# Attention block: two PSUM banks for the products of the maxima, one for the front, the shift split after its transpose

### What is the reference?

```python
def _layernorm(x, axis=-1, eps=1e-05):
    ...
    return (x - m) / jnp.sqrt(v + eps)
...
        # attention, x is 16 x 256 x 256, NH, NOPE, ROPE, VD = (16, 128, 64, 128), QC, KVC = (192, 64)
        scale = (NOPE + ROPE) ** (-0.5)
        c_q = _rms(jnp.einsum('bsh,qh->bsq', x, w_q_down), q_norm_w)
        q_nope = jnp.einsum('bsq,dq->bsd', c_q, w_q_nope).reshape(B, S, NH, NOPE).transpose(0, 2, 1, 3)
        q_rope = jnp.einsum('bsq,dq->bsd', c_q, w_q_rope).reshape(B, S, NH, ROPE).transpose(0, 2, 1, 3)
        c_kv = _rms(jnp.einsum('bsh,ch->bsc', x, w_kv_down), kv_norm_w)
        k_rope = jnp.einsum('bsh,rh->bsr', x, w_k_rope)
        ...
        k_nope = jnp.einsum('bsc,dc->bsd', c_kv, w_k_nope).reshape(B, S, NH, NOPE).transpose(0, 2, 1, 3)
        v = jnp.einsum('bsc,dc->bsd', c_kv, w_v_up).reshape(B, S, NH, VD).transpose(0, 2, 1, 3)
        ...
        attn = jnp.einsum('bhqd,bhkd->bhqk', q, k) * scale
        attn = jax.nn.softmax(attn.astype(jnp.float32), axis=-1).astype(q.dtype)
        out = jnp.einsum('bhqk,bhkd->bhqd', attn, v)
        out = out.transpose(0, 2, 1, 3).reshape(B, S, NH * VD)
        return jnp.einsum('bsd,hd->bsh', out, w_o)
...
        # feed-forward, 256 -> 1024 -> 256, weights quantised to FP4 levels in blocks of 32
        x = mxfp4_matmul(inputs, q_up, s_up, BLOCK_SIZE) + up_bias
        x = jax.nn.gelu(x)
        x = mxfp4_matmul(x, q_dn, s_dn, BLOCK_SIZE) + down_bias
...
    x = x + _L0_attn_ref(_layernorm(x, axis=-1), ...)
    x = x + _L0_ffn_ref(_layernorm(x, axis=-1), ...)
```

### What was edited?

The two PSUM banks of the front become one, and the freed bank goes to the maxima: M and B alternate between two banks, so each waits for the bank's use two jobs ago and no longer for the one before. The shift was split by VectorE into a bfloat16 high and low part (128 x 8) before the transpose, and ScalarE then placed both as 8 rows. Now the float32 maxima are transposed, ScalarE copies them to 4 rows of bfloat16, and VectorE writes what is left over to 4 other rows (32 to 35). The constant term of the logits moves from row 32 to row 64. The job lists of all engines and the prologue are new; those of TensorE and ScalarE are shown, and those of VectorE, GpSimd and the DMA queue and the prologue are left out.

```diff
 PE_ORDER = [
-    ("S", 0, 0), ("M", 4, 0), ("S", 1, 0), ("PV", 15, -1), ("downA", 0, -2), ("down", 0, -2), ("~dnT", 0, 0),
-    ("~dnT", 1, 0), ("M", 5, 0), ("S", 2, 0), ("~dnT", 2, 0), ("xT", 0, 1), ("OT", 0, -1), ("PV", 0, 0),
-    ("M", 6, 0), ("D", 0, 1), ("S", 3, 0), ("OT", 1, -1), ("~dnT", 3, 0), ("M", 7, 0), ("D", 1, 1),
-    ("PV", 1, 0), ("PV", 2, 0), ("OT", 3, -1), ("B", 1, 0), ("S", 4, 0), ("~upB", 0, 0), ("~upB", 1, 0),
-    ("OT", 2, -1), ("~wo", 0, 0), ("KT", 0, 1), ("cT", 0, 1), ("~wo", 1, 0), ("M", 8, 0), ("PV", 3, 0),
-    ("S", 5, 0), ("projA", 0, -1), ("S", 6, 0), ("M", 9, 0), ("~n", 0, 0), ("PV", 4, 0), ("~wo", 2, 0),
-    ("~wo", 3, 0), ("Qr", 0, 1), ("M", 10, 0), ("PV", 5, 0), ("S", 7, 0), ("Qc", 0, 1), ("PV", 6, 0),
-    ("M", 11, 0), ("proj", 0, -1), ("B", 2, 0), ("~n", 1, 0), ("~wo", 4, 0), ("Qr", 1, 1), ("M", 12, 0),
-    ("PV", 7, 0), ("~wo", 5, 0), ("S", 8, 0), ("Qc", 1, 1), ("S", 9, 0), ("M", 13, 0), ("~n", 2, 0),
-    ("x2T", 0, -1), ("Qr", 2, 1), ("~wo", 6, 0), ("~wo", 7, 0), ("S", 10, 0), ("M", 14, 0), ("PV", 8, 0),
-    ("S", 11, 0), ("PV", 9, 0), ("M", 15, 0), ("up", 0, -1), ("PV", 10, 0), ("Qc", 2, 1), ("up", 1, -1),
-    ("PV", 11, 0), ("Qr", 3, 1), ("B", 3, 0), ("up", 2, -1), ("~dnB", 0, 0), ("S", 12, 0), ("M", 0, 1),
-    ("S", 13, 0), ("up", 3, -1), ("M", 1, 1), ("~n", 3, 0), ("M", 2, 1), ("Qc", 3, 1), ("M", 3, 1),
-    ("S", 14, 0), ("PV", 12, 0), ("S", 15, 0), ("PV", 13, 0), ("~mT", 3, 0), ("B", 0, 1), ("PV", 14, 0),
-    ("~mB", 3, 0), ("~dnB", 1, 0),
+    ("PV", 9, -1), ("B", 3, -1), ("up", 2, -2), ("~dnT", 0, 0), ("M", 0, 0), ("~dnT", 1, 0), ("S", 11, -1),
+    ("Qc", 2, 0), ("PV", 10, -1), ("M", 1, 0), ("S", 12, -1), ("M", 2, 0), ("~dnT", 2, 0), ("S", 13, -1),
+    ("M", 3, 0), ("up", 3, -2), ("PV", 11, -1), ("Qr", 3, 0), ("S", 14, -1), ("~dnT", 3, 0), ("B", 0, 0),
+    ("PV", 12, -1), ("M", 4, 0), ("PV", 13, -1), ("S", 15, -1), ("M", 5, 0), ("Qc", 3, 0), ("M", 6, 0),
+    ("~upB", 0, 0), ("S", 0, 0), ("PV", 14, -1), ("M", 7, 0), ("S", 1, 0), ("PV", 15, -1), ("downA", 0, -2),
+    ("B", 1, 0), ("xT", 0, 1), ("~upB", 1, 0), ("down", 0, -2), ("D", 0, 1), ("~wo", 0, 0), ("S", 2, 0),
+    ("OT", 0, -1), ("PV", 0, 0), ("M", 8, 0), ("S", 3, 0), ("~wo", 1, 0), ("~n", 0, 0), ("PV", 1, 0),
+    ("OT", 1, -1), ("D", 1, 1), ("S", 4, 0), ("OT", 3, -1), ("PV", 2, 0), ("M", 9, 0), ("~wo", 2, 0),
+    ("M", 10, 0), ("~wo", 3, 0), ("S", 5, 0), ("~n", 1, 0), ("OT", 2, -1), ("PV", 3, 0), ("~wo", 4, 0),
+    ("KT", 0, 1), ("S", 6, 0), ("projA", 0, -1), ("~wo", 5, 0), ("M", 11, 0), ("cT", 0, 1), ("~n", 2, 0),
+    ("proj", 0, -1), ("PV", 4, 0), ("B", 2, 0), ("~wo", 6, 0), ("Qr", 0, 1), ("S", 7, 0), ("~wo", 7, 0),
+    ("Qc", 0, 1), ("M", 12, 0), ("PV", 5, 0), ("PV", 6, 0), ("S", 8, 0), ("Qr", 1, 1), ("S", 9, 0),
+    ("M", 13, 0), ("x2T", 0, -1), ("~dnB", 0, 0), ("PV", 7, 0), ("M", 14, 0), ("Qc", 1, 1), ("up", 0, -1),
+    ("~n", 3, 0), ("M", 15, 0), ("~mT", 3, 0), ("~mB", 3, 0), ("S", 10, 0), ("up", 1, -1), ("PV", 8, 0),
+    ("~dnB", 1, 0), ("Qr", 2, 1),
 ]
 ACT_ORDER = [
-    ("~dnT", 0, 0), ("exp", 0, 0), ("hi", 0, 0), ("~dnT", 1, 0), ("exp", 1, 0), ("hi", 1, 0), ("exp", 2, 0),
-    ("xT", 0, 1), ("OT", 0, -1), ("~dnT", 2, 0), ("hi", 2, 0), ("D", 0, 1), ("~dnT", 3, 0), ("exp", 3, 0),
-    ("OT", 1, -1), ("D", 1, 1), ("OT", 3, -1), ("shift", 1, 0), ("hi", 3, 0), ("~upB", 0, 0), ("exp", 4, 0),
-    ("~upB", 1, 0), ("OT", 2, -1), ("hi", 4, 0), ("~wo", 0, 0), ("KT", 0, 1), ("cT", 0, 1), ("~wo", 1, 0),
-    ("exp", 5, 0), ("hi", 5, 0), ("exp", 6, 0), ("~n", 0, 0), ("~wo", 2, 0), ("~wo", 3, 0), ("hi", 6, 0),
-    ("Qr", 0, 1), ("exp", 7, 0), ("Qc", 0, 1), ("hi", 7, 0), ("~n", 1, 0), ("rhi", 0, 1), ("shift", 2, 0),
-    ("~wo", 4, 0), ("exp", 8, 0), ("~wo", 5, 0), ("Qr", 1, 1), ("Qc", 1, 1), ("~n", 2, 0), ("hi", 8, 0),
-    ("exp", 9, 0), ("~wo", 6, 0), ("hi", 9, 0), ("x2T", 0, -1), ("Qr", 2, 1), ("exp", 10, 0), ("rhi", 1, 1),
-    ("hi", 10, 0), ("exp", 11, 0), ("hi", 11, 0), ("up", 0, -1), ("~wo", 7, 0), ("Qc", 2, 1), ("rhi", 2, 1),
-    ("up", 1, -1), ("tanh", 0, -1), ("shift", 3, 0), ("up", 2, -1), ("~dnB", 0, 0), ("exp", 12, 0),
-    ("high", 0, -1), ("tanh", 1, -1), ("up", 3, -1), ("tanh", 2, -1), ("high", 1, -1), ("hi", 12, 0),
-    ("exp", 13, 0), ("tanh", 3, -1), ("~n", 3, 0), ("hi", 13, 0), ("Qr", 3, 1), ("high", 2, -1),
-    ("high", 3, -1), ("Qc", 3, 1), ("exp", 14, 0), ("hi", 14, 0), ("exp", 15, 0), ("~dnB", 1, 0), ("hi", 15, 0),
-    ("shift", 0, 1), ("rhi", 3, 1),
+    ("shift", 3, -1), ("Qr", 2, 0), ("~dnT", 0, 0), ("exp", 11, -1), ("up", 2, -2), ("hi", 11, -1),
+    ("~dnT", 1, 0), ("~dnT", 2, 0), ("tanh", 1, -2), ("exp", 12, -1), ("Qc", 2, 0), ("high", 0, -2),
+    ("hi", 12, -1), ("exp", 13, -1), ("up", 3, -2), ("rhi", 2, 0), ("hi", 13, -1), ("exp", 14, -1),
+    ("tanh", 2, -2), ("shift", 0, 0), ("high", 1, -2), ("hi", 14, -1), ("Qr", 3, 0), ("tanh", 3, -2),
+    ("exp", 15, -1), ("high", 2, -2), ("~dnT", 3, 0), ("~upB", 0, 0), ("hi", 15, -1), ("high", 3, -2),
+    ("Qc", 3, 0), ("xT", 0, 1), ("exp", 0, 0), ("hi", 0, 0), ("~upB", 1, 0), ("~wo", 0, 0), ("exp", 1, 0),
+    ("shift", 1, 0), ("rhi", 3, 0), ("hi", 1, 0), ("exp", 2, 0), ("OT", 0, -1), ("D", 0, 1), ("~wo", 1, 0),
+    ("hi", 2, 0), ("exp", 3, 0), ("OT", 1, -1), ("~n", 0, 0), ("hi", 3, 0), ("D", 1, 1), ("exp", 4, 0),
+    ("~wo", 2, 0), ("OT", 3, -1), ("~wo", 3, 0), ("hi", 4, 0), ("OT", 2, -1), ("exp", 5, 0), ("~n", 1, 0),
+    ("hi", 5, 0), ("~wo", 4, 0), ("KT", 0, 1), ("~wo", 5, 0), ("cT", 0, 1), ("~n", 2, 0), ("~wo", 6, 0),
+    ("exp", 6, 0), ("hi", 6, 0), ("Qr", 0, 1), ("shift", 2, 0), ("exp", 7, 0), ("Qc", 0, 1), ("hi", 7, 0),
+    ("~wo", 7, 0), ("exp", 8, 0), ("hi", 8, 0), ("Qr", 1, 1), ("rhi", 0, 1), ("~dnB", 0, 0), ("x2T", 0, -1),
+    ("exp", 9, 0), ("hi", 9, 0), ("Qc", 1, 1), ("~n", 3, 0), ("up", 0, -1), ("exp", 10, 0), ("up", 1, -1),
+    ("~dnB", 1, 0), ("tanh", 0, -1), ("rhi", 1, 1), ("hi", 10, 0),
 ]
...
 def run(order, task, prep_task):
 
+    mine = {(kind, k) for kind, k, d in order}
     for kind, k in PROLOGUE:
-        if (kind, k, 0) in order or (kind, k, 1) in order:
+        if (kind, k) in mine:
             task(Batch(0), (kind, k))
         elif kind not in TASKS:
             prep_task((kind, k))
...
         stage_c = [sb(f"stage_c{i}", [P, 2, 2, S], F16) for i in range(2)]
         stage_r = [sb(f"stage_r{i}", [P, 2, 2, S], F16) for i in range(2)]
         nmax = sb("nmax", [P, 2, QT, QUAD])
-        nsplit = sb("nsplit", [P, 2, QT, 2 * QUAD], BF16)
         rows = [sb(f"rows{i}", [P, S], BF16) for i in range(2)]
         pick = sb("pick", [P, QUAD, P], BF16)
         picked = sb("picked", [P, 2, QUAD])
...
 
         l_bank = [ps("bank_l0"), ps("bank_l1")]
         o_bank = ps("bank_o", 1024)
-        m_bank = ps("bank_m")
-        f_bank = [ps("bank_f0"), ps("bank_f1")]
+        m_bank = [ps("bank_m0"), ps("bank_m1")]
+        f_bank = ps("bank_f")
         b_bank = ps("bank_b")
-        s_rows = m_bank[0:2 * QUAD, 0:P].bitcast(BF16)
 
 
         ident_zeroed, ident_made, ident16_made = sem("ident_zeroed"), sem("ident_made"), sem("ident16_made")
...
         qc_moved = [sem(f"qc_moved{i}") for i in range(NQ)]
         qr_moved = [sem(f"qr_moved{i}") for i in range(NQ)]
         tops_ready, max_found = sem("tops_ready"), sem("max_found")
-        shift_high, shift_split, shift_turned, shift_placed = (
-            sem(n) for n in ("shift_high", "shift_split", "shift_turned", "shift_placed"))
+        shift_turned, shift_high, shift_placed = (
+            sem(n) for n in ("shift_turned", "shift_high", "shift_placed"))
         rows_zeroed, rows_set, pick_summed, picks_made, ones_set = (
             sem(n) for n in ("rows_zeroed", "rows_set", "pick_summed", "picks_made", "ones_set"))
         logits_ready, probs_ready = sem("logits_ready"), sem("probs_ready")
...
         prep = [(kind, k, "dve" if kind in ("ma", "mb", "mT", "mB") else "act") for kind, k in prep]
         prep_at = {(j[0], j[1]): i for i, j in enumerate(prep)}
         prep_at_max = {j[1]: i + 1 for i, j in enumerate(p for p in prep if p[0] == "mT")}
-        prep_banks = [l_bank[0], l_bank[1], o_bank[:, 0:512], o_bank[:, 512:1024], m_bank, b_bank]
+        prep_banks = [l_bank[0], l_bank[1], o_bank[:, 0:512], o_bank[:, 512:1024], m_bank[0], b_bank]
 
         def prep_bank(i):
             return prep_banks[i % 6] if i < early else b_bank
...
                 pe.wait_ge(prep_act if prep[before(i)][2] == "act" else prep_dve, prep_count(before(i)))
 
         def front_bank(n, j):
-            return f_bank[(NF * n.parity + FRONT.index(j)) % 2]
+            return f_bank
+
+        def tops_bank(j):
+            return m_bank[TOPS.index(j) % 2]
 
         def free_front(pe, n, j):
 
-            k = FRONT.index(j) - 2
+            k = FRONT.index(j) - 1
             m = n if k >= 0 else n.plus(-1)
             if m.const < 0:
                 return
...
```

(78 more changed lines are left out.)

### What did one profiled run look like?

The page is one execution under the profiler, slowest core; times in us unless marked ns, Lnnn a source line. Parts: engine busy times, 40 slices in busy tenths (PEclk is TensorE's granted clock), DMA queues, the critical chain, the costliest instruction groups (busy, mean ns, idle before and its releaser), DMA issues.

```text
span 1089.1 us, 25290 instructions
## 1 busy us (share of the span) xinstructions
PE 905.7 (83%) x9671; PEld 757.5 (70%) x9671; DVE 817.6 (75%) x1609; ACT 723.9 (66%) x1443; POOL 522.7 (48%) x680
## 2 busy tenths in 40 slices
PE   5347778989898989898989899898989898988654
PEld 4325566778696868686878778786968686867542
DVE  4885888787878787878787887878787878786522
ACT  3234465776768686859686867767686869594714
POOL 3045252646564555646364646465545546361101
PEclk9567898999999999999999999999999999999875
DMA  8112121121212111212121211212121112121000
GB/s 245 40 29 59 51 55 33 46 63 35 75 30 72 37 48 49 54 50 57 40 67 42 62 48 42 67 35 74 31 64 45 48 50 53 41 57 34 7 10 10
DMA packets 67158, 56.01 MB, mean 51 GB/s; under 512 B 15896, under 2 KB 65760, under 8 KB 67040
## 3 DMA queue, kind: packets, MB, share of 16 engines
q1 hardware_dynamic: 65856, 52.94, 18.6%
q10 hardware_dynamic: 1184, 1.48, 0.4%
HBM read 16.62 MB, written 4.19 MB: 19 GB/s over the span
## 4 chain that ended last, share of the span: by engine, by line
PE 50%; ACT 25%; issue 8%; POOL 8%; DVE 6%; DMA 2%; SPq 1%; POOLq 0%; ACTq 0%; DVEq 0%
PE bank_b L1148 14%; PE bank_l L1148 12%; PE bank_f L1148 8%; ACT quant L788 5%; PE bank_o L1148 5%; ACT bank_l L715 4%; ACT pt_hi L720 4%; PE bank_m L1337 3%; ACT quant L797 3%; PE bank_b L1285 3%; ACT late L803 3%; POOL rp L633 2%; POOL rp L638 2%; ACT rows L729 1%; ACT stage_c L767 1%
## 5 line engine op out<-in xcount | busy, mean ns | idle before, releaser
L715 ACT ACTIVATE bank_l<-bank_l,small 128x512 f32<-128x512 f32 x256 | 168.9, 660 | 169.8 <-PE bank_l L1148 169.6
L1026 DVE TENSOR_REDUCE nmax<-bank_m 128x2 f32<-128x512 f32 x256 | 175.4, 685 | 69.0 <-PE bank_m L1337 65.4
L830 DVE SCALAR_TENSOR_TENSOR pt_lo<-bank_l,pt_hi 128x512 f16<-128x512 f32 x256 | 173.9, 685 | 56.0 <-ACT pt_hi L720 54.7
L633 POOL TENSOR_TENSOR rp<-qraw,trig 128x512 f32<-128x512 f32 x64 | 82.2, 1285 | 221.5 <-ACT qraw L763 217.8
L720 ACT ACTIVATE pt_hi<-bank_l 128x512 f16<-128x512 f32 x256 | 151.7, 592 | 4.4 <-ACT bank_l L715 0.3
L1148 PE MATMUL bank_l<-rows,pick 128*128 128x256 bf16 x512 | 141.5, 276 | 0.0
L648 POOL TENSOR_TENSOR late<-quant,late 128x512 f16<-128x512 f32 x64 | 73.6, 1161 | 112.7 <-ACT late L803 112.7
L1148 PE MATMUL bank_l<-late,k_hi 128*128 128x256 f16 x512 | 99.9, 277 | 32.1 <-DVE pt_lo L830 18.9
L1148 PE MATMUL bank_o<-c_hi,pt_hi 128*128 128x65 f16 x1024 | 120.4, 195 | 7.3 <-DVE pt_lo L830 7.3
L1148 PE MATMUL bank_o<-c_lo,pt_hi 128*128 128x65 f16 x1024 | 120.6, 194 | 0.0
L1148 PE MATMUL bank_o<-c_hi,pt_lo 128*128 128x65 f16 x1024 | 119.4, 194 | 0.0
(11 more groups left out here) (240 smaller groups left out, 2704.6 us busy)
## 6 DMA issues: line engine op xcount, KB each, us to landing
q<-stage_r SPq DMA_DIRECT2D x256, 32.0 KB, 1.9
q<-stage_c SPq DMA_DIRECT2D x64, 128.0 KB, 2.4
late<-stage_c SPq DMA_DIRECT2D x64, 128.0 KB, 2.4
late<-stage_r SPq DMA_DIRECT2D x256, 32.0 KB, 1.9
xb<-L_attn_x_in SPq DMA_DIRECT2D x16, 256.0 KB, 2.9
out<-ob SPq DMA_DIRECT2D x16, 256.0 KB, 2.8
xf<-L_attn_x_in SPq DMA_DIRECT2D x15, 256.0 KB, 3.1
wo_n<-L_attn_w_o_in SPq DMA_DIRECT2D x4, 512.0 KB, 4.6
```

What stands on the lines that cost most here:

```text
L633: pool.tensor_tensor(r[:], u[:], trig[:, 0:1, :].to_broadcast([P, 2, S]), ALU.mult).then_inc(qr_parts, 1)
L715: act.activation(l_bank[h % 2][:], l_bank[h % 2][:], ACT.Exp, scale=inv_s).then_inc(probs_ready, 1)
L830: return dve.scalar_tensor_tensor(out=dst, in0=src, scalar=factor, in1=high, op0=ALU.mult, op1=ALU.subtract)
L1026: dve.tensor_reduce(nmax[:, h // QUAD % 2, :, h % QUAD], m_bank[:].rearrange("p (t s) -> p t s", t=QT), AX.X, ALU.max, negate=True).then_i ...
```

### What were the times without the change?

| what | value |
|---|---|
| median of 3 runs | 1091.76 us |
| profiled execution's own time | 1091.15 us |
| its span | 1089.1 us |
| busy over the span: TensorE, VectorE, ScalarE, GpSimd | 905.7, 817.6, 723.9, 522.7 us |
| busy from 300 to 900 us: TensorE, VectorE, ScalarE, GpSimd | 544.25, 478.60, 444.38, 331.24 us |
| TensorE busy: 0 to 130, 130 to 300, 900 to 1010, 1010 to 1050, 1050 to 1089 us | 72.95, 148.08, 96.10, 24.25, 20.03 us |
| granted TensorE clock, share of full: 0 to 130, 300 to 900, 1050 to 1089 us | 0.76, 1.00, 0.65 |
| chain that ended last, share of the span: TensorE, ScalarE, issue, GpSimd, VectorE | 50%, 25%, 8%, 8%, 6% |
| one batch in the steady middle: from one logits job of the chain to the same job a batch later | 399.86 to 457.77 us |
| TensorE in the trace at 406.95 us: four float32 transposes of 128 x 128 in a row | 0.44 us |

### Did it help?

The kernel now needs 5.5% less time.

The changed kernel took 1032.1 us (median of 4 runs, 1029.66 to 1034.92) against 1092.7 us for the kernel before on the same chip (1091.29 to 1093.93). The ratio is 0.9447, with a 95% interval of 0.9418 to 0.9475. The profiled span went from 1089.1 to 1030.7 us.

A forecast was written before the change was run, and what follows sets the result against it. Bound by an in-order TensorE with gaps: 34.9 us of 600 makes 51 over the steady 880 us, less 7 leaves 44, about 40% returns, so some 26 us gain; predicted 1065 us, range 1036 to 1094.

The forecast's parts named there:

- The logits' wait for the shift: TensorE's logits waiting for a shift ScalarE has just placed: 13.9 us between 300 and 900 us, most of it to go.
- The shift's new form: VectorE loses two steps of 0.16 and 0.19 us a quad and gets one about as long; a small addition.
- 34.9 us of removed waits: TensorE's waits for the maximum (21.0 us) and for the shift (13.9 us), of 600 us; 51 us over the steady 880 us.
- 7 us for transposes: Eight shift transposes per batch become float32, about 0.05 us more each on estimate; some 7 us in all.
- 40%: Share of the 44 us expected back as waits for the low probabilities or the front bank, leaving some 26 us.
- the single front bank: Slower case, 0.15 chance: 12 front jobs a batch wait up to 1.28 us for their bank; ends near 1110 us.
- the 17.9 us: TensorE's logits waiting for the low half of the probabilities two heads back, of 600 us; claimed untouched by the change.
- The wait for the maximum: TensorE's products of the maxima waiting until VectorE has reduced the one bank: 21.0 us of 600, attacked by two banks.

### Why was the prediction wrong?

**The main cause.** The kernel got 60 us faster because the products of the maxima have a second bank and the new job lists lean on it in both ways that it allows: a product is written while the last one is reduced, and a turned shift stays while further products run. When the changed kernel was made to wait again for the maximum of the product before, it took 1135.3 us, and when it was made to wait for a shift to be placed, 1127.6 us, against 1032.1 us. Each use is worth more to these lists (103 and 95 us) than the whole gain. These prices hold for these lists alone and don't add up, and part of them is not waiting: per batch TensorE's idle time grew by 5.0 and 3.9 us, and its busy time for the same products by 1.8 and 2.6 us, with a granted clock of 0.98 and 0.95 in place of 1.00.

Neither half of the change gained anything against the kernel before when it ran by itself. The old lists on the new banks took 1338.0 us, and the second bank for the maxima was worth 4 us of that (1342.3 us without it, the front still on one bank). The new lists on the old banks took 1186.0 us.

**What held.** The forecast was faster, by way of waits of an in-order TensorE and not of less work, and that is what the profile shows: TensorE is busy 902.2 us after and 905.7 before, and over thirteen whole batches its idle time per batch went from 5.59 to 2.61 us. The logits' wait for the shift, 13.9 us of 600, is gone, as expected from a list that turns each shift six or more jobs ahead. The shift's new form was called a small cost, and it is none that can be measured: with the old split put back in the changed kernel, each split close behind its maxima, the kernel took 1034.4 us. The prediction had read VectorE's two old steps at their medians, 0.16 and 0.19 us; in the mean over the run they took 0.47 us each, some over 1 us (0.27 us each under the new lists). The new step takes 0.41 us.

**What failed: the sum.** The prediction added up 34.9 us of removed waits in 600, made 51 us of them over a steady part of 880 us, charged 7 us for transposes in float32, and took 40% off the 44 us left, for new waits at the single front bank and for the low half of the probabilities. That left 26 us, some 22 us for the 753 us of thirteen whole batches. These batches became 40.6 us shorter, and the start and the end, which stood in no term, another 17.8 us.

The 40% was near in size and wrong in place, so its size is luck. Of 600 us, products of the maxima still wait 14.4 us (21.0 before), now for a shift to be placed (9.7) or with nothing shown (4.7); the values wait 1.2 us more, and the front bank takes 1.4 us. That is 17.0 of the 34.9 us, or 49%, and only 1.4 of it at a place that the prediction named. The low half, the other place, did not grow but fell, as told next. The front bank took little with the new list, which keeps front jobs apart; the same bank given up in the old lists cost 250 us. Which of the two it would be was to be read off the list. (A batch has thirteen front jobs, not twelve.) The 7 us for transposes were too much: two float32 transposes hold TensorE for 0.22 us after (305.18 to 305.40 us), and two bfloat16 ones held it for 0.21 us before (313.02 to 313.23).

**What failed: "nothing in the change attacks the 17.9 us".** This is the largest term that the prediction put at nothing within the steady part. The wait of the logits for the low half two heads back fell from 17.9 to 7.7 us of 600. It goes with the new lists: it was 7.3 us with the old split of the shift put back in them. In the trace before, ScalarE ran GELU jobs between the high half of head 11 and that of head 12, and the product and the logits behind them waited in turn (TensorE's timeline before, 440 to 460 us, start, length, wait ahead):

```profile
449.83 0.39 PE L1337 MATMUL bank_m<-k_hi,q 128*128 128x256 f16 x2 [1.76 <-DVE nmax L1026]
451.66 0.39 PE L1337 MATMUL bank_m<-k_hi,q 128*128 128x256 f16 x2 [0.35 <-DVE nmax L1026]
453.84 0.39 PE L1148 MATMUL bank_l<-late,k_hi 128*128 128x256 f16 x2 [1.79 <-DVE pt_lo L830]
```

ScalarE's own timeline around it, before: the high half of head 11, then of head 12, 11.9 us apart:

```profile
438.79 0.60 ACT L720 ACTIVATE pt_hi<-bank_l 128x512 f16<-128x512 f32 x1
...
450.70 0.57 ACT L720 ACTIVATE pt_hi<-bank_l 128x512 f16<-128x512 f32 x1
```

and after, where ScalarE takes GELU jobs between several high halves, and no two high halves of the stretch from 300 to 900 us start more than 7.1 us apart (6.4 us here):

```profile
409.77 0.60 ACT L722 ACTIVATE pt_hi<-bank_l 128x512 f16<-128x512 f32 x1
...
416.19 0.57 ACT L722 ACTIVATE pt_hi<-bank_l 128x512 f16<-128x512 f32 x1
```

That the GELU's place made the difference is read from the traces and not shown by a run. The run meant to show it, with ScalarE's and VectorE's GELU jobs reordered on the old banks, took 1090.9 us and gained nothing, though its order shortened the 11.9 us only to 10.2.

**What failed: the waits were treated as a sum.** The wait for the maximum at 449.83 stands ahead of one for the low half that ends at 453.84, so on its own it was probably not worth its length; no run shows this for the kernel before. The old lists with one front bank show the effect: a second bank for the maxima took away 15.3 us of waiting for them in 600, and the wait for the front's eviction grew from 36.4 to 52.9 us.

**What was left out: the start and the end.** The third batch starts 12.3 us earlier and the first output is written 11.9 us earlier (220.1 for 232.0 us); what lies behind the start of the last batch is 5.5 us shorter. The sum went over the steady part only. The first output came at 234.1 us when the changed kernel had to wait for each maximum again, and at 231.5 us when it had to wait for each shift, so the gain at the start needs the second bank too. How much of it the new order of the first jobs brings, and what shortens the end, is not shown.

**A rule beside it.** The Trainium skill, on the page "Perfetto Trace Analysis", section "Optimizing Tensor Performance", says that independent groups of products should rotate through different PSUM banks, so that one is evacuated while the next runs. The changed kernel agrees with it: 103 us are lost when that overlap is taken away. Under the old lists, with the front on one bank, the same bank brought 4 us: TensorE then waited for the next job that was not ready.

**What stays open.** Whether some other order of the jobs on the old banks would reach 1032 us. Two were tried, 1090.9 and 1099.9 us, and neither was a strong try. No run had two banks for both the maxima and the front, so what the second bank for the maxima brings to the old lists without the loss at the front is open as well.

### What carries over to other kernels?

In a pipeline of in-order lists, a bank is worth what the lists make of it: price a second bank together with the list that will use it, and look at which wait ends last behind the one that it removes. A list that was fitted to one set of buffers can lose far more than a buffer's own eviction time on another set (250 us for a bank that no wait had named, part of it at a lower granted clock), and one job left behind a long stretch of another engine's work can hide the whole effect (1100.9 against 1034.4 us for the place of one split). To find what a buffer is worth in the final kernel, add its old wait back to that kernel and change as little else as possible, and read how much of the loss is waiting: here 5.0 of 6.7 and 3.9 of 6.4 us a batch were, and the rest was busy time of TensorE at a granted clock of 0.98 and 0.95 in place of 1.00.
